# Another order of the attention's steps on every engine, and the experts picked in two lots

## The chip, the cores and the metric

The kernel runs on one core of a Trainium2 chip. The metric is device time in microseconds (us) from the first to the last instruction and what lies around them, as the median of several runs. The core has five engines that run their own instruction streams and wait for each other through semaphores: TensorE (PE in the rows; matmuls, with PEld for its weight loads), VectorE (DVE), ScalarE (ACT), GpSimd (POOL) and SyncE (SP, which here issues DMAs). TensorE's clock has two levels, shown as a granted clock of 0.50 (1.2 GHz) or 1.00 (2.4 GHz).

## The reference

A tower of three graph layers over 8192 frames (128 x 64) gives each frame, called a token here, 64 channels. Then come an attention block and a mixture of experts, each with a layer norm in front and a residual around it:

```python
h = _L0_tok_ref(x, ...)                       # 3 graph layers, mean over the nodes: [128, 64, 64]
h = h + attn(layernorm(h))                    # causal within 64 tokens, relu(logits)/row count, no softmax
h = h + ffn(layernorm(h))
# ffn:
gate_logits = xf @ Wg + bg                    # 8 experts
top_w, top_i = jax.lax.top_k(gate_logits, 2)
top_w = softmax(top_w)
w_dense = sum(one_hot(top_i) * top_w)
out = sum over e of w_dense[:, e] * (gelu(xf @ W1[e] + b1[e]) @ W2[e] + b2[e])
```

## The kernel before

The kernel has three stages. The tower loops over 205 steps of 40 frames and leaves `hbar` in SBUF. The attention then works on 16 quads; a quad is 512 tokens, four tiles of 128. The expert stage loops over the same 16 quads with 16 chunks each (8 experts, 2 halves). All operands of the last two stages lie in SBUF (in the tile that the rows call xs) or in PSUM (bank), so no row there is about a load.

**The attention is a software pipeline.** In phase p every engine works on four quads: `first` is quad p, `second` p-1, `third` p-2, `last` p-3 (before, also `after`, p-4). `phases()` runs phases 0 to 3, a hardware loop over phases 4 to 15, and phases 16 to 19 that drain. Each engine has its own `phase()`, and the order in which steps are written there is the order in which that engine runs them; an engine that waits holds back all that is written behind. A quad goes through these steps (lines of before):

- first: the h product on TensorE (L1251), VectorE's add into `hs` (L1049), statistics (L1008, L1011, L1014; `stats`), ScalarE's square root (L696), VectorE's four-instruction reciprocal root (L1021 to L1033; `root_steps`), and on POOL centre (L511), scale (L514) and, after ScalarE's copy to fp16 high parts (`hi`, L710), the low parts (`lo`, L554).
- second: TensorE turns xn over (L1258), ScalarE copies it out (`xt`, L685), TensorE's score product (L1263, L1264), ScalarE's `shi` (L700), VectorE's `slo` (L1064).
- third: logits and values on TensorE (L1268 to L1278), ScalarE's `attn` and `vo` (L690, L692), TensorE's context (L1286), VectorE's `h2` (L1073) and the second norm's statistics.
- last: the second norm as above (ScalarE L680, VectorE L1021 to L1033, POOL L511, L514, ScalarE hi L705, POOL lo L548), TensorE turns x2 over (L1258), ScalarE copies it to `xn2t` (L714), TensorE's gates (L1294), VectorE's gate add into `gl` (L1042). In before the gates and the gate add of a quad are done as `after`, one phase later.

The semaphores e_* belong to the first norm and the attention, f_* to the second norm.

**After the attention** VectorE picks each token's two best experts for all 64 tiles at once (L1097 to L1107, instructions of 512 columns), ScalarE takes the Exp of the gap of the two scores (L721), VectorE makes the weights (L1110 to L1116) and only then starts its part of the expert loop (`gelu_low`, L1125 and L1129; `weigh`, L1139). ScalarE's loop does Gelu (L730) and high parts (L735), TensorE the z products (L1332) and y products (L1350).

Of the kernel before, what the change touches and what calls it, by code (L numbers as in the profile page):

```python
# [36 lines left out]
P = 128  # L37
# [3 lines left out]
D = 64  # L41
# [59 lines left out]
def build(nc, dram, out):  # L101
    ctx = ExitStack()
    with ctx:
# [369 lines left out]
        def _(pool):  # L473
# [43 lines left out]
            def phase(quad):  # L517
                ahead = quad(-1)
                if ahead:
                    hb_copy(*ahead)  # L520
                first, last = quad(0), quad(3)
                if last:
                    n, k = last
                    done(pool, f_ag, n, QUAD)
                    free(pool, f_hi, n, 2)
                    free(pool, f_lo, n, 2)
                    center(n, k, x2, h2_of(n), norms[1]).then_inc(f_xc, 1)
                if first:
# [5 lines left out]
                if last:  # L534
                    n, k = last
                    done(pool, f_rs, n)
                    done(pool, f_xc, n)
                    scale(x2, norms[1], k).then_inc(f_xn, 1)
# [5 lines left out]
                if last:  # L544
                    n, k = last
                    done(pool, f_hi, n)
                    split = halves(x2hl[k % 2])
                    pool.tensor_tensor(split[:, :, 1, :], by_tile(x2[k % 2]), split[:, :, 0, :], ALU.subtract)\  # L548
                        .then_inc(f_lo, 1)
                if first:  # L550
                    n, k = first
# [54 lines left out]
        def _(act):  # L606
# [68 lines left out]
            def phase(quad):  # L675
                first, second, third, last = [quad(g) for g in range(4)]
                if last:
                    n, k = last
                    done(act, f_ve, n)
                    act.activation(norms[1][k]["rs"], norms[1][k]["ve"], ACT.Sqrt).then_inc(f_rt, 1)  # L680
                if second:
                    n, k = second
                    done(act, e_t, n)
                    free(act, e_v, n, 2)
                    act.activation(xt[k % 2], xbank(k)[:, 0:QTOK // 2].bitcast(F16), ACT.Copy).then_inc(e_xt, 1)  # L685
                if third:
                    n, k = third
# [13 lines left out]
                if last:  # L701
                    n, k = last
                    done(act, f_xn, n)
                    free(act, f_t, n, 2)
                    act.activation(halves(x2hl[k % 2])[:, :, 0, :], by_tile(x2[k % 2]), ACT.Copy).then_inc(f_hi, 1)  # L705
                if first:
# [3 lines left out]
                    act.activation(halves(xhl[k % 2])[:, :, 0, :], by_tile(xn[k % 2]), ACT.Copy).then_inc(e_hi, 1)  # L710
                if last:
                    n, k = last
                    done(act, f_t, n)
                    act.activation(xn2t[:, bass.ds(n * QTOK, QTOK)], xbank(k)[:, 0:QTOK // 2].bitcast(F16), ACT.Copy)\  # L714
                       .then_inc(f_x2t, 1)

# [28 lines left out]
        def _(v):  # L745
# [291 lines left out]
            def phase(quad):  # L1037
                first, second, third, last, after = [quad(g) for g in range(5)]
                if after:
                    n, k = after  # L1040
                    done(v, f_g, n)
                    v.tensor_tensor(gl[:, bass.ds(n * QUAD * E, QUAD * E)].rearrange("p (t e) -> p t e", e=E),  # L1042
                                    xbank(k)[:, QUAD * D:QUAD * D + QUAD * E].rearrange("p (t e) -> p t e", e=E),
                                    bg[:, :, :].broadcast_to([P, QUAD, E]), ALU.add).then_inc(f_gl, 1)
                if first:
# [4 lines left out]
                                    bias2[:, :].unsqueeze(1).broadcast_to([P, QUAD, D]), ALU.add).then_inc(e_hs, 1)  # L1050
                chains = []
                if last:
                    n, k = last
                    chains.append(root_steps(n, k, norms[1], f_rt, f_nw, f_rs))
                    for step in chains[0]:
                        step()
                if first:
                    n, k = first
# [7 lines left out]
                if first:  # L1066
                    n, k = first
                    for step in root_steps(n, k, norms[0], e_rt, e_nw, e_rs):
                        step()
                if third:  # L1070
# [5 lines left out]
                    stats(n, k, h2_of(n), norms[1], f_bs, f_ag, f_ve)  # L1076

            phases(v, phase)


# [6 lines left out]

            gl3 = gl.rearrange("p (t e) -> p t e", e=E)
            gl23 = gl2.rearrange("p (t e) -> p t e", e=E)
            same3 = same.rearrange("p (t e) -> p t e", e=E)  # L1090
            wd3 = wd.rearrange("p (t e) -> p t e", e=E)
            hit3 = hit.rearrange("p (t e) -> p t e", e=E)
            wide = lambda a: a.unsqueeze(2).broadcast_to([P, TILES, E])
            places = iotam.unsqueeze(1).broadcast_to([P, TILES, E])

            def pick_top(scores, value, hits):
                step(v.tensor_tensor(same3, scores, wide(value), ALU.is_equal))  # L1097
                step(v.tensor_tensor(same3, same3, places, ALU.mult))
                step(v.tensor_reduce(spot, same3, X, ALU.min))
                step(v.tensor_tensor(hits, places, wide(spot), ALU.is_equal))  # L1100

            done(v, f_gl, QUADS - 1)
            step(v.tensor_reduce(top1, gl3, X, ALU.max))
            pick_top(gl3, top1, wd3)
            step(v.scalar_tensor_tensor(gl2, wd, -3.0e38, gl, ALU.mult, ALU.add))
            step(v.tensor_reduce(top2, gl23, X, ALU.max))
            v.tensor_tensor(gap, top2, top1, ALU.subtract).then_inc(c_gap, 1)  # L1107
            pick_top(gl23, top2, hit3)
            v.wait_ge(c_exp, 1)
            step(v.tensor_scalar(den, egap, 1.0, None, ALU.add))  # L1110
            step(v.reciprocal(prob[:, 0:TILES], den))
            step(v.tensor_tensor(prob[:, TILES:2 * TILES], prob[:, 0:TILES], egap, ALU.mult))
            for k, dst in enumerate((wd3, hit3)):
                step(v.tensor_tensor(dst, dst, wide(prob[:, k * TILES:(k + 1) * TILES]), ALU.mult))
            step(v.tensor_tensor(wd, wd, hit, ALU.add))
            step(v.tensor_scalar(wds, wd, c["isy"], None, ALU.mult))  # L1116


# [36 lines left out]
        def _(pe):  # L1155
# [143 lines left out]
            def phase(quad):  # L1299
                first, second, third, last, after = [quad(g) for g in range(5)]  # L1300
                if after:
                    gates(*after)
                if first:
# [8 lines left out]
                if second:  # L1312
                    s_product(*second)
                if third:
                    context(*third)
                if last:
                    n, k = last
                    done(pe, f_lo, n)
                    turn_over(n, k, x2hl, f_t)

            phases(pe, phase)
# [90 lines left out]
```

## Time and profile before

| what | us |
|---|---|
| median of 3 runs | 2851.48 (2851.47 to 2852.22) |
| the profiled execution | 2850.78 |
| its span, first to last instruction | 2849.0 |
| tower | to about 2347 |
| set-up of the attention | 2350 to 2377 |
| attention, from VectorE's first add to the last gate add | 2377.33 to 2545.07 |
| picks and weights on VectorE | 2545.30 to 2557.17 |
| expert stage, from VectorE's first step | 2557.17 to 2849 |

A row of a timeline gives the start in us of the span, the duration, the engine, the line and the operation; brackets at its end give the idle time of the engine before it and what ended it.

### The profile page before, as it was taken

Reading aid. Unit: us, or ns where it says so; the run is one execution under the profiler, and the core shown is the slowest. Engines: PE = TensorE matmul, PEld = TensorE weight load, DVE = VectorE, ACT = ScalarE, POOL = GpSimd, SP = SyncE. Lnnn points to the kernel's source line nnn. Section 1 sums busy time; section 2 is a strip of 40 time slices with the busy share of each in tenths; the row PEclk is TensorE's granted clock in tenths of the full one; section 3 lists DMA queues with packets and bytes.
Section 4 is the critical chain, followed back from the end, with each engine's and each line's share of the span. In section 5 each row is a group of like instructions: output and inputs, shape, how many; then the busy total and the mean of one; then the engine's idle time right before and its main releaser. Section 6 shows DMA issues by size and latency. Waiting matters only on the chain.

```text
span 2849.0 us, 98352 instructions
## 1 busy us (share of the span) xinstructions
PE 2643.2 (93%) x29483; PEld 2152.9 (76%) x29483; DVE 2661.4 (93%) x5181; ACT 2545.1 (89%) x6119; POOL 1978.1 (69%) x2248
## 2 busy tenths in 40 slices
PE   0999999999999999999999999999999995768887
PEld 0888888888888888888888888888888874544444
DVE  7999999999999999999999999999999996559998
ACT  0999999999999999999999999999999982349998
POOL 0788887888878788787888878788787872422222
PEclk9999999999999999999999999999999995569999
DMA  6000000000000000000000000000000000000000
GB/s 143 10 10 10 10 10 10 10 10 10 10 10 10 10 10 10 10 10 10 10 10 10 9 10 10 10 10 10 10 10 10 10 7 1 0 1 6 7 7 10
DMA packets 150717, 34.59 MB, mean 12 GB/s; under 512 B 148299, under 2 KB 148811, under 8 KB 150567
## 3 DMA queue, kind: packets, MB, share of 16 engines
q1 hardware_dynamic: 149399, 33.69, 6.2%
q10 hardware_dynamic: 1296, 0.63, 0.1%
q8 instruction: 10, 0.16, 0.0%
q14 instruction: 12, 0.10, 0.0%
HBM read 9.87 MB, written 2.10 MB: 4 GB/s over the span
## 4 chain that ended last, share of the span: by engine, by line
PE 82%; issue 8%; POOL 4%; DVE 2%; ACT 1%; SPq 1%; DMA 1%; POOLq 0%; ACTq 0%; DVEq 0%
PE bank L1176 40%; PE bank L1192 28%; PE bank L1164 11%; POOL xs L580 2%; PE bank L1158 1%; DMA xcur<-xs 1%; PE bank L1251 1%; PE bank L1258 1%; PE bank L1273 0%; POOL xs L587 0%; SPq L420 0%; POOL xs L589 0%; POOL xs L514 0%; POOL xs L548 0%; ACT xs L714 0%
## 5 line engine op out<-in xcount | busy, mean ns | idle before, releaser
L478 POOL TENSOR_TENSOR ptlo<-pt,pthi 128x375 f16<-128x375 f32 x1640 | 1457.7, 900 | 472.6 <-ACT pthi L619 472.5
L1176 PE MATMUL bank<-ablk,h0hi 125*128 125x150 f16 (+1 forms) x9840 | 1294.1, 239 | 0.9 <-DVE h0lo L887 0.9
L1176 PE MATMUL bank<-ablk,h0lo 125*128 125x150 f16 (+1 forms) x4920 | 1129.3, 239 | 0.0
L887 DVE SCALAR_TENSOR_TENSOR h0lo<-bank,h0hi 125x384 f16<-125x384 f32 x1640 | 905.9, 552 | 68.1 <-ACT h0hi L614 11.4
L619 ACT ACTIVATE pt<-bank 128x375 f32<-128x375 f32 x1640 | 801.9, 489 | 75.8 <-PE bank L1176 3.1
L614 ACT ACTIVATE h0hi<-bank 125x384 f16<-125x384 f32 x1640 | 832.0, 507 | 15.4 <-PE bank L1164 15.4
L1176 PEld LDWEIGHTS bank<-ablk,h0hi 125*128 125x128 f16 x9840 | 839.2, 97 | 4.4 <-DVE h0lo L887 1.2
L619 ACT ACTIVATE pthi<-bank 128x375 f16<-128x375 f32 x1640 | 802.5, 489 | 0.0
L899 DVE SCALAR_TENSOR_TENSOR q<-bank,col,abar 128x375 f32<-128x375 f32 x1230 | 739.0, 601 | 1.0 <-PE bank L1192 0.9
L1164 PEld LDWEIGHTS bank<-w0b,yt 72*128 72x128 f16 x4920 | 400.4, 100 | 228.8 <-DMA yt<-ylo 66.0
L910 DVE TENSOR_REDUCE hbar<-q 128x750 f32 (+1 forms) x615 | 568.3, 924 | 0.2
L1164 PE MATMUL bank<-w0b,yt 72*128 72x128 f16 x4920 | 547.8, 219 | 11.3 <-DMA w0b<-w0x 11.0
L1192 PE MATMUL bank<-pthi,w1shi 128*128 128x375 f16 x1640 | 531.5, 324 | 1.3 <-POOL ptlo L478 1.3
L1192 PE MATMUL bank<-ptlo,w1shi 128*128 128x375 f16 x1640 | 528.7, 322 | 0.0
L1192 PE MATMUL bank<-pthi,w1slo 128*128 128x375 f16 x1640 | 527.5, 322 | 0.0
L1176 PEld LDWEIGHTS bank<-ablk,h0lo 125*128 125x128 f16 x4920 | 472.2, 96 | 2.7
L488 POOL TENSOR_TENSOR qaway<-h1away,abar 128x375 f32<-128x375 f32 x410 | 404.3, 986 | 0.0
L627 ACT ACTIVATE h1away<-bank,col 128x375 f32<-128x375 f32 x410 | 240.7, 587 | 0.0
L1192 PEld LDWEIGHTS bank<-ptlo,w1shi 128*128 128x128 f16 x1640 | 158.4, 97 | 104.0
L910 DVE TENSOR_REDUCE hbar<-qaway 128x375 f32 (+1 forms) x410 | 218.9, 534 | 0.0
L580 POOL TENSOR_TENSOR xs<-xs 128x512 f32<-128x512 f32 x48 | 60.7, 1265 | 213.8 <-DVE xs L1139 213.8
L1350 PEld LDWEIGHTS bank<-xs 128*128 128x128 f16 x3072 | 117.0, 99 | 121.9 <-DVE xs L1129 104.9
(227 smaller groups left out, 2188.7 us busy)
## 6 DMA issues: line engine op xcount, KB each, us to landing
yt<-yhi SPq DMA_DIRECT2D x816, 8.8 KB
yt<-ylo SPq DMA_DIRECT2D x816, 8.8 KB
xs<-in_x SPq DMA_DIRECT2D x20, 360.4 KB, 18.3
xcur<-xs SPq DMA_DIRECT2D x205, 35.2 KB, 2.2
out<-xs SPq DMA_DIRECT2D x16, 128.0 KB, 2.0
ew<-in_ew SPq DMA_DIRECT2D x3, 512.0 KB
bn1row<-in_bn1t ACTq DMA_DIRECT2D x1, 320.0 KB, 5.0
bn2row<-in_bn2t ACTq DMA_DIRECT2D x1, 160.0 KB, 7.1
```

The costliest lines, as they stand in the source:

```text
L478: pool.tensor_tensor(ptlo[:, s % PBUF, :], pt[:, s % PBUF, :], pthi[:, s % PBUF, :], ALU.subtract)\
L488: pool.tensor_tensor(qaway[:, k, :], h1away[:, :], abar[:, :, :].rearrange("p f u -> p (f u)"), ALU.mult).then_inc(away_q, 1)
L580: pool.tensor_tensor(part(0), part(0), part(k), ALU.add).then_inc(d_pool, 1)
L614: act.activation(h0hi[:, s % HBUF, :], bank[s % 2][0:BLOCK, 0:BLOCKS * C], ACT.Relu).then_inc(hi_done, 1)
L619: act.activation(dst[:, s % PBUF, :], bank[2 + s % 2][:, 0:GROUP], ACT.Copy, scale=PSCALE)\
L627: act.activation(h1away[:, :], bank[4 + s % 2][:, 0:GROUP], ACT.Relu, bias=cols["beta1"])\
L887: v.scalar_tensor_tensor(h0lo[:, s % HBUF, :], bank[s % 2][0:BLOCK, 0:BLOCKS * C], 0.0, h0hi[:, s % HBUF, :], ALU.max, ALU.subtract).then_ ...
L899: v.scalar_tensor_tensor(q[:, NEAR.index(s), :], bank[4 + s % 2][:, 0:GROUP], c["nbeta1"], abar[:, :, :].rearrange("p f u -> p (f u)"), AL ...
L910: v.tensor_reduce(frames, src[:, k:k + n, :].rearrange("p g (f u) -> p (g f) u", u=V), X, ALU.add)\
L1164: mm = pe.matmul(bank[s % 2][:, b * C:(b + 1) * C], yt[:, n:n + P], w0b[:, r * C:(r + 1) * C], start=True, stop=True, skip_group_check=True)
L1176: mm = pe.matmul(bank[2 + s % 2][:, c0:c0 + width], h[:, s % HBUF, b * C:(b + 1) * C], a[0:BLOCK, ABASE[b]:ABASE[b] + width], start=first, ...
L1192: mm = pe.matmul(bank[4 + s % 2][:, 0:GROUP], w[:, :], p[:, s % PBUF, :], start=(w is w1shi and p is pthi), stop=(p is ptlo))
```

## The change

Every engine's `phase()` gets another order, and nothing that is computed changes.

- ScalarE: `xt` first, then the last quad's root and `hi`, then `attn`, `vo`, the first quad's root, `shi`, `xn2t`, and the first quad's `hi`.
- VectorE: the last quad's root, the first quad's add, statistics and root in one piece, `slo`, `h2` with its statistics, and the gate add of the last quad (no `after` any more).
- POOL: the three steps of the last quad together, then the three of the first.
- TensorE: the turn of x2 stands before the context, the gates right behind it, in the same phase.
- The picks are split: the first 12 quads (`early`, 48 tiles, 384 columns) are picked inside the drain, the best after phase 16 and the second best after phase 17; the last 4 quads (`late`, 16 tiles, 128 columns) after the last gate add. The weights (`combine`) are made behind the third chunk of the expert loop, with the scale `isy` applied to 64 columns instead of 512.
- ScalarE's Gelu on a dummy tile ahead of the loop is gone, and TensorE's z products wait for the last gate add, not for the first instruction of the pick.

```diff
 # vector
             def phase(quad):
-                first, second, third, last, after = [quad(g) for g in range(5)]
...
+                first, second, third, last = [quad(g) for g in range(4)]
+                if last:
+                    n, k = last
+                    for step in root_steps(n, k, norms[1], f_rt, f_nw, f_rs):
+                        step()
                 if first:
                     n, k = first
                     done(v, e_h, n)
...
                     stats(n, k, hs[k], norms[0], e_bs, e_ag, e_ve)
+                    for step in root_steps(n, k, norms[0], e_rt, e_nw, e_rs):
+                        step()
                 if second:
...
-                if first:
-                    n, k = first
-                    for step in root_steps(n, k, norms[0], e_rt, e_nw, e_rs):
-                        step()
                 if third:
...
+                if last:
+                    n, k = last
+                    done(v, f_g, n)
...
+            early = slice(0, (QUADS - RING) * QUAD)
+            late = slice((QUADS - RING) * QUAD, TILES)
...
+            done(v, f_gl, QUADS - RING)
+            for p in range(QUADS, QUADS + RING - 1):
+                phase(lambda g, p=p: (p - g, (p - g) % RING) if p - g < QUADS else None)
+                if p == QUADS:
+                    pick_first(early)
+                if p == QUADS + 1:
+                    second_score(early)
+                    pick_top(gl23, top2, hit3, early)
 
             done(v, f_gl, QUADS - 1)
...
+            pick_first(late)
+            second_score(late)
             v.tensor_tensor(gap, top2, top1, ALU.subtract).then_inc(c_gap, 1)
...
+            pick_top(gl23, top2, hit3, late)
...
                     gelu_low(j, e)
+                    if not behind and e == 2:
+                        combine()
 # scalar, after the attention
-            act.wait_ge(c_dve, 14)
-            act.activation(egap, den, ACT.Gelu)
 # tensor, ahead of the z products
-            pe.wait_ge(c_dve, 1)
+            done(pe, f_gl, QUADS - 1)
```

ScalarE's stream, phase 16 of before (there is no first quad any more): root of the last quad, `xt`, `attn`, `vo`, `shi`, `hi` of the last quad, `xn2t`.

```order
L680 ACTIVATE xs<-xs 128x4
L685 ACTIVATE xs<-bank 128x512
L690 ACTIVATE xs<-bank 128x512
L692 ACTIVATE xs<-bank 128x256
L700 ACTIVATE xs<-bank 128x512
L705 ACTIVATE xs<-xs 128x4x64
L714 ACTIVATE xs<-bank 128x512
```

The same phase after: `xt` (L673), root and `hi` of the last quad (L677, L680), `attn` and `vo` (L685, L687), `shi` (L695), `xn2t` (L699).

```order
L673 ACTIVATE xs<-bank 128x512
L677 ACTIVATE xs<-xs 128x4
L680 ACTIVATE xs<-xs 128x4x64
L685 ACTIVATE xs<-bank 128x512
L687 ACTIVATE xs<-bank 128x256
L695 ACTIVATE xs<-bank 128x512
L699 ACTIVATE xs<-bank 128x512
```

The last quad's `hi` moved ahead of `attn`, `vo` and `shi`, so these now stand behind its wait for POOL.

VectorE's stream, phase 17 of before: gate add of quad 13, root of quad 14, `h2` and statistics of quad 15.

```order
L1042 TENSOR_TENSOR xs<-bank,bg 128x32
L1021 RECIPROCAL xs<-xs 128x4
L1025 SCALAR_TENSOR_TENSOR xs<-xs 128x4
L1029 TENSOR_TENSOR xs<-xs 128x4
L1033 SCALAR_TENSOR_TENSOR xs<-xs 128x4
L1073 SCALAR_TENSOR_TENSOR xs<-bank,share,xs 128x256
L1008 BN_STATS xs<-xs 128x6 x4
```

The same place after: gate add of quad 13 (L1054), the best of the early lot (L1072 to L1078), then the root of quad 14 (L1007 to L1019) and `h2` of quad 15 (L1047).

```order
L1054 TENSOR_TENSOR xs<-bank,bg 128x32
L1078 TENSOR_REDUCE xs<-xs 128x48
L1072 TENSOR_TENSOR xs<-xs 128x384
L1073 TENSOR_TENSOR xs<-xs 128x384
L1074 TENSOR_REDUCE xs<-xs 128x48
L1075 TENSOR_TENSOR xs<-xs 128x384
L1007 RECIPROCAL xs<-xs 128x4
L1011 SCALAR_TENSOR_TENSOR xs<-xs 128x4
L1015 TENSOR_TENSOR xs<-xs 128x4
L1019 SCALAR_TENSOR_TENSOR xs<-xs 128x4
L1047 SCALAR_TENSOR_TENSOR xs<-bank,share,xs 128x256
```

Five instructions of 384 columns came between the gate add of quad 13 and the root of quad 14; six more stand in the same way ahead of the root of quad 15.

TensorE's stream, end of phase 16 of before: score product, context, turn of x2, gates.

```order
L1264 MATMUL bank<-xs,mlo 128x512
L1286 MATMUL bank<-xs 128x64 x4
L1258 MATMUL bank<-ident,xs 128x128 x4
L1294 MATMUL bank<-ghw,xs 128x8
L1294 MATMUL bank<-glw,xs 128x8
```

The same place after: score product (L1265), turn of x2 (L1259), context (L1287), gates (L1295).

```order
L1265 MATMUL bank<-xs,mlo 128x512
L1259 MATMUL bank<-ident,xs 128x128 x4
L1287 MATMUL bank<-xs 128x64 x4
L1295 MATMUL bank<-ghw,xs 128x8
L1295 MATMUL bank<-glw,xs 128x8
```

The turn of x2 moved ahead of the context; in the loop the gates also moved ahead of the next phase's h product from behind its phase border.

## Rows read from the trace of the kernel before

**Rows 1.** Windows: busy us (count) of PE, PEld, DVE, ACT, POOL; clock; DMA

```profile
2380.00:2400.00 20.00, 14.30 (x81) 10.99 (x82) 10.59 (x57) 7.32 (x18) 8.42 (x14) 0.50 0.00 1
2460.00:2480.00 20.00, 14.30 (x99) 11.27 (x97) 9.96 (x58) 7.20 (x18) 8.36 (x14) 0.67 0.00 0
```

**Rows 2.** Chain of waits in the attention: start, us, engine and line

```profile
2404.30 1.94 PE bank L1251 x8
...
2473.67 0.61 POOL xs L514
...
2475.51 0.61 ACT xs L714
...
2517.87 1.94 PE bank L1251 x8
```

**Rows 3.** Timeline, quad 0 passing its first norm at the start

```profile
2377.33 0.42 DVE L1049 TENSOR_TENSOR xs<-bank,bias 128x256 f32<-128x256 f32 x1
...
2379.27 0.21 ACT L696 ACTIVATE xs<-xs 128x4 f32<-128x4 f32 x1 [13.02 <-DVE xs L1014]
2379.51 0.18 DVE L1021 RECIPROCAL xs<-xs 128x4 f32<-128x4 f32 x1 [0.27 <-ACT xs L696]
...
2380.36 0.61 POOL L514 TENSOR_TENSOR xs<-xs 128x256 f32<-128x256 f32 x1 [0.62 <-DVE xs L1033]
...
2381.00 0.42 ACT L710 ACTIVATE xs<-xs 128x256 f16<-128x256 f32 x1 [1.53 <-POOL xs L514]
2381.50 0.67 POOL L554 TENSOR_TENSOR xs<-xs 128x256 f16<-128x256 f32 x1 [0.53 <-ACT xs L710]
...
2382.22 0.61 PE L1258 MATMUL bank<-ident,xs 128*128 128x128 f16 x4 [12.30 <-POOL xs L554]
...
2382.86 0.60 ACT L685 ACTIVATE xs<-bank 128x512 f16<-128x512 f16 x1 [1.44 <-PE bank L1258]
2383.36 0.20 ACT L696 ACTIVATE xs<-xs 128x4 f32<-128x4 f32 x1
```

**Rows 4.** Timeline of several engines, phases 2 to 4

```profile
2388.53 0.61 PE L1258 MATMUL bank<-ident,xs 128*128 128x128 f16 x4 [2.37 <-POOL xs L554]
2388.93 0.63 PE L1268 MATMUL bank<-barred,ident_b 128*128 128x512 bf16 x1
...
2391.79 1.94 PE L1286 MATMUL bank<-xs 128*128 128x64 f32 x8
2393.52 1.91 PE L1251 MATMUL bank<-w2s,xs 128*128 128x64 f32 x8
...
2406.70 0.60 ACT L685 ACTIVATE xs<-bank 128x512 f16<-128x512 f16 x1 [3.13 <-PE bank L1258]
2408.88 0.38 ACT L692 ACTIVATE xs<-bank 128x256 f32<-128x256 f32 x1
2409.40 1.94 PE L1286 MATMUL bank<-xs 128*128 128x64 f32 x8 [0.17 <-ACT xs L692]
2411.54 0.48 DVE L1073 SCALAR_TENSOR_TENSOR xs<-bank,share,xs 128x256 f32 x1 [0.28 <-PE bank L1286]
2414.16 0.18 PE L1294 MATMUL bank<-ghw,xs 128*128 128x8 f16 x1 [0.92 <-ACT xs L714]
...
2414.79 0.45 PE L1251 MATMUL bank<-w2s,xs 128*128 128x64 f32 x1
```

**Rows 5.** Timeline of VectorE (and ScalarE's table load), picks to expert stage

```profile
2545.07 0.19 DVE L1042 TENSOR_TENSOR xs<-bank,bg 128x32 f32<-128x32 f32 x1 [3.65 <-PE bank L1294]
2545.30 0.69 DVE L1103 TENSOR_REDUCE xs<-xs 128x64 f32<-128x512 f32 x1
...
2550.36 0.23 DVE L1107 TENSOR_TENSOR xs<-xs 128x64 f32<-128x64 f32 x1
...
2550.99 1.28 ACT L725 ACT_TABLE_LOAD   x1
...
2557.17 0.75 DVE L1125 TENSOR_SCALAR xs<-bank,col 128x512 f16<-128x512 f32 x1
```

More of the change, by code:

```diff
@@ L527, in phase @@
                     center(n, k, x2, h2_of(n), norms[1]).then_inc(f_xc, 1)
+                    done(pool, f_rs, n)
+                    done(pool, f_xc, n)
+                    scale(x2, norms[1], k).then_inc(f_xn, 1)
+                    done(pool, f_hi, n)
+                    split = halves(x2hl[k % 2])
+                    pool.tensor_tensor(split[:, :, 1, :], by_tile(x2[k % 2]), split[:, :, 0, :], ALU.subtract)\
+                        .then_inc(f_lo, 1)
                 if first:
@@ L702, in phase @@
                     n, k = last
[L703 to L705 removed]
+                    done(act, f_t, n)
+                    act.activation(xn2t[:, bass.ds(n * QTOK, QTOK)], xbank(k)[:, 0:QTOK // 2].bitcast(F16), ACT.Copy)\
+                       .then_inc(f_x2t, 1)
                 if first:
@@ L1076, in phase @@
                     stats(n, k, h2_of(n), norms[1], f_bs, f_ag, f_ve)
-            phases(v, phase)
+                if last:
+                    n, k = last
+                    done(v, f_g, n)
+                    v.tensor_tensor(gl[:, bass.ds(n * QUAD * E, QUAD * E)].rearrange("p (t e) -> p t e", e=E),
+                                    xbank(k)[:, QUAD * D:QUAD * D + QUAD * E].rearrange("p (t e) -> p t e", e=E),
+                                    bg[:, :, :].broadcast_to([P, QUAD, E]), ALU.add).then_inc(f_gl, 1)
             n = [0]
@@ L1086, in step @@
                 v.wait_ge(c_dve, n[0])
[L1088 to L1100, printed above, removed]
+            gl3, gl23, same3, wd3, hit3 = [a.rearrange("p (t e) -> p t e", e=E) for a in (gl, gl2, same, wd, hit)]
@@ new lines, in wide, with pick_top @@
+            def wide(a, tiles):
+                return a[:, tiles].unsqueeze(2).broadcast_to([P, tiles.stop - tiles.start, E])
+            def pick_top(scores, value, hits, tiles):
+                places = iotam.unsqueeze(1).broadcast_to([P, tiles.stop - tiles.start, E])
+                step(v.tensor_tensor(same3[:, tiles], scores[:, tiles], wide(value, tiles), ALU.is_equal))
+                step(v.tensor_tensor(same3[:, tiles], same3[:, tiles], places, ALU.mult))
+                step(v.tensor_reduce(spot[:, tiles], same3[:, tiles], X, ALU.min))
+                step(v.tensor_tensor(hits[:, tiles], places, wide(spot, tiles), ALU.is_equal))
@@ new lines, in pick_first, with second_score, combine @@
+            def pick_first(tiles):
+                step(v.tensor_reduce(top1[:, tiles], gl3[:, tiles], X, ALU.max))
+                pick_top(gl3, top1, wd3, tiles)
+            def second_score(tiles):
+                step(v.scalar_tensor_tensor(gl23[:, tiles], wd3[:, tiles], -3.0e38, gl3[:, tiles], ALU.mult, ALU.add))
+                step(v.tensor_reduce(top2[:, tiles], gl23[:, tiles], X, ALU.max))
+            def combine():
+                v.wait_ge(c_exp, 1)
+                step(v.tensor_scalar(den, egap, 1.0, None, ALU.add))
+                step(v.reciprocal(den, den))
+                step(v.tensor_scalar(prob[:, 0:TILES], den, c["isy"], None, ALU.mult))
+                step(v.tensor_tensor(prob[:, TILES:2 * TILES], prob[:, 0:TILES], egap, ALU.mult))
+                for k, dst in enumerate((wd3, hit3)):
+                    step(v.tensor_tensor(dst, dst, wide(prob, slice(k * TILES, (k + 1) * TILES)), ALU.mult))
+                step(v.tensor_tensor(wds, wd, hit, ALU.add))
@@ new lines, in _ @@
+            early = slice(0, (QUADS - RING) * QUAD)
+            late = slice((QUADS - RING) * QUAD, TILES)
+            for p in range(RING):
+                phase(lambda g, p=p: (p - g, (p - g) % RING) if p >= g else None)
+            with v.Fori(1, QUADS // RING) as i:
+                for r in range(RING):
+                    phase(lambda g, r=r: (RING * i + (r - g), (r - g) % RING))
+            done(v, f_gl, QUADS - RING)
[6 more added lines that the diff above has]
+                    pick_top(gl23, top2, hit3, early)
@@ L1111, in _ @@
[L1111 to L1116, printed above, removed]
+            pick_top(gl23, top2, hit3, late)
             def gelu_low(j, e):
@@ L1299, in phase @@
             def phase(quad):
-                first, second, third, last, after = [quad(g) for g in range(5)]
-                if after:
-                    gates(*after)
+                first, second, third, last = [quad(g) for g in range(4)]
                 if first:
@@ L1319, in phase @@
                     turn_over(n, k, x2hl, f_t)
+                if third:
+                    context(*third)
+                if last:
+                    gates(*last)
             phases(pe, phase)
```

52 lines of the change are left out of this document (5 added, 47 removed).

## The prediction

> **What bounds the kernel now.** I read the page's slices first, then the windows of the stretches after the graph tower, then the chain of waits, then single instructions. The tower ends near 2347 us and the change does not touch it. The expert stage starts at 2557 us and keeps ScalarE and VectorE nearly full. The attention between them has no full engine: TensorE is busy 14.3 of 20 us, ScalarE and POOL 7 to 8 [rows 1]. So latency rules there. The chain goes round once per phase: TensorE, ScalarE, VectorE, POOL, TensorE, ScalarE, TensorE [rows 2]. The h product of quad 4 starts at 2404.30 and that of quad 15 at 2517.87 [rows 2]: 11 periods of 10.32 us. In one period the POOL scale of x2 (L514) waits for VectorE's root, which stands behind slo, which waits for ScalarE's shi; then come lo, the turn of x2, xn2t on ScalarE (L714) and the gates [rows 2]. In short, the last quad's norm runs after everything else of its phase, and the next phase waits for its gates. After the last gates VectorE picks the experts alone: first gate add 2545.07, first expert step 2557.17, 12.1 us [rows 5].
>
> **The change part by part.** I time one phase of the new order from its h product, with hand-offs taken from single instructions at the lower clock.
>
> *Steady phase.* Now the last quad's norm comes early. h product to xt on ScalarE: 2406.70 - 2404.30 = 2.40 [rows 2, 4]. ScalarE takes its next instruction 0.50 after xt began (2382.86 to 2383.36 [rows 3]); that is now the root of the last quad, at 2.90. From root to turn the start of the stage shows every hop once, with nothing in the way: ScalarE root 2379.27, VectorE 2379.51, POOL scale 2380.36, ScalarE hi 2381.00, POOL lo 2381.50, TensorE 2382.22 [rows 3], 2.95 in all. Turn of x2 at 5.85; context 0.40 later (2388.53 to 2388.93 [rows 4]) at 6.25; gates 1.73 later (2391.79 to 2393.52, context to what follows [rows 4]) at 7.98; next h product 0.63 later (2414.16 to 2414.79 [rows 4]) at 8.61. TensorE's loop at the lower clock is thus 8.61 us against 10.32.
>
> What is late next: VectorE now holds the first quad's h add behind the last quad's root (it could start at 2.4, it starts at about 3.9 = 2.90 + 2379.51 - 2379.27 + 0.85 at most). Queued behind are its statistics and, through them, ScalarE's root, POOL's three steps and the next turn of xn. That loop is xt to root 0.50, root and its hand-on 1.09 at most, h add to next root 1.94 (2377.33 to 2379.27), root to turn 2.95, turn to xt 0.64 (2382.22 to 2382.86) [rows 3]: 7.1 us at most. The third loop is the last norm itself: root to turn 2.95, turn to context 0.40, context to h2 2.14 (2409.40 to 2411.54 [rows 4]), h2 to root as h add to root, 1.94: 7.4 us. Both are below 8.61, so TensorE's loop sets the period while the clock is low, and about 7.1 is the floor whatever the clock. On ScalarE, hi of the last quad waits for POOL with attn, vo, the first root and shi queued behind it; TensorE's context waits for attn and vo. hi starts at 2.90 + 1.73 = 4.63 and is 0.42 long [rows 3], attn takes 0.50 of ScalarE as xt does, vo ends 0.38 after it begins [rows 4]: 5.93, and the context may start at 6.25. The wait is covered with 0.3 us to spare; without that cover each us counts fully.
>
> *The clock.* It decides where between 8.61 and 7.1 the period falls. The granted clock is 0.50 (1.2 GHz) at 2380 to 2400 and 0.67 on average at 2460 to 2480, which only a mix with 1.00 (2.4 GHz) gives [rows 1]. TensorE is busy 14.3 of 20 us, 7.4 us of a period of 10.32; in 8.61 that leaves 1.2 us idle instead of 2.9. What runs after a dense stretch (turn, context, gates, next h product) is now all on its loop, so a full clock there pays. I take the middle of the two ends, 7.85, since the trace shows both levels in this stage. The Trainium skill, "TensorE: Matmul & The Clock Gate", section "Why this matters for your kernels", advises dense matmul work without long idle gaps to hold the full clock; by it the denser phase would sit at the floor. The trace agrees only half: the stretch 2380 to 2400 has TensorE busy 14.3 of 20 us and still 0.50 [rows 1]. That outcome is the second rival.
>
> *Filling.* Turn of xn of quad 1 stood at 2388.53 [rows 4] because VectorE put slo before the root; in the new order the root goes on when ScalarE is done (2383.36 + 0.24 + 0.85 + 0.64 + 0.50 + 0.72 = 2386.3). Gain 2.2 us, carried to the h product of quad 3 (2393.52 becomes 2391.3).
>
> *Twelve periods* from the h product of quad 3 to that of quad 15: 2517.87 - 2393.52 = 124.35 before, 12 x 7.85 = 94.2 after: -30.1 (ends: 12 x 8.61 = 103.3, -21.0; 12 x 7.1 = 85.2, -39.1).
>
> *Draining, where the change costs.* Before, the last gate add follows the h product of quad 15 by 2545.07 - 2517.87 = 27.2 us. After, by the same hops: context (13) 6.25, h2 (13) 2.14 later at 8.39, root (13) 1.94 later at 10.33, turn of x2 (13) 2.95 later at 13.3 (that of xn of quad 15 is through by then), context (14) 13.7, h2 (14) 15.8, its statistics and the gate add done 18.0. Here VectorE does the first pick of the early lot, 5 instructions of 384 columns. A 512-column one is spaced 0.72 (2545.30 to 2550.36 for seven), a 64-column one 0.26 (0.23 and the 0.03 between two [rows 5]), so 384 columns give about 0.59: 2.9 us. The root of quad 14, which TensorE needs, stands behind it: 20.9, turn 23.6 (2.71 from VectorE's root [rows 3]), context (15) 24.0, h2 (15) 26.2, gate add 28.3. Then 6 more instructions, 3.5 us, ahead of the root of quad 15: 31.8, turn 34.5, and from turn to gate add 0.64 to ScalarE [rows 3], 0.61 there [rows 2] and about half a us for the gates: 36.3. That is +9.1 us: 6.4 from the two picks, the rest because attn of quad 15 now waits behind hi of quad 14 on ScalarE. Two contexts at the full clock would take about 1.5 off: +7.5 to +10.
>
> *Picks and combine.* After the last gate add (0.23), 7 instructions of 128 columns at 0.33 (same line) are 2.3, then gap: at 2.5 instead of 5.3. Exp 0.26 later, Gelu's table 0.37 after that (2550.99, 1.28 long [rows 5]): the first Gelu can begin at 4.4, and VectorE's first expert step one ScalarE pass later (0.60 over 512 columns [rows 4], taken as 0.8) at 5.2 instead of 12.1. Removing the early dummy Gelu costs nothing, as the table then loads right after Exp in both. The combine, three instructions at 0.72 and four of 64 columns at 0.26 or, for the reciprocal, more, is 3.2 to 3.5 us, say 3.5, now behind the third chunk on VectorE. All of it counts if VectorE sets the pace (gain 12.1 - 5.2 - 3.5 = 3.4); ScalarE, ahead of it, would gain 5. I take -4.
>
> *Sum* against the profiled execution's 2850.78: -2.2 - 30.1 + 9.1 - 4.0 = -27.2, so 2823.6; the median lies 0.7 higher: 2824.3, say 2825.
>
> **The rivals.** (1) The clock stays at 1.2 GHz through the attention: -2.2 - 21.0 + 9.1 - 4 = -18.1, 2833. For it: the window at 2380; against it: the one at 2460 [rows 1]. (2) Full clock on the loop throughout: -2.2 - 39.1 + 7.6 - 5 = -38.7, 2813. (3) Slower: the two norms fall in series. The place is VectorE, where the first quad's root now stands ahead of slo and h2. If ScalarE delivers that root after context is done (it has about 2.4 us to spare: 6.0 against 8.4), h2 and the last norm start only then, and a period becomes h add to next turn, 1.94 + 2.95, plus the last loop, 7.4: 12.3 us. Twelve of them give +23, with the rest +26: 2878. It decides from a delay of 2.4 us. No row here shows a hand-off of such a length, so it is unlikely. (4) No real change: each of some ten hand-offs on the loop costs 0.15 more than at the start of the stage, the period stays at 10.1, and the shorter pick pays for the longer drain: -2.2 - 3 + 9 - 4, about 2851.
>
> **How the numbers follow.** Forecast, a clock that alternates: 0.52 (2818 to 2830). Clock low, 2833: 0.26. Clock full, 2813: 0.14. No change: 0.05. Slower: 0.03. The range reaches from the full-clock case to the low one with its drain and combine at their dear ends (2833 + 2.5) and 0.3 us more per period: 2813 to 2839. About 0.2% is what a measurement can tell from no change, here 5.7 us. Faster by more: 0.92; within: 0.05; slower: 0.03.
>
> **What would show it.** h products 7 to 8.6 us apart; POOL's scale of x2 some 4 us after the h product; the last gate add about 36 us after the last h product, with VectorE's 384-column rows just ahead of the roots of quads 14 and 15; the first Gelu about 4.4 us after the last gate add; combine covered in part by ScalarE's run-ahead. I am wrong if the h products stay over 10 us apart, if the picks fall into gaps of the drain, or if the first expert round loses what the shorter pick gained.

## The result and the profile after

| what | before | after |
|---|---|---|
| median (us) | 2851.47 (2847.66 to 2852.22, 5 runs) | 2837.59 (2834.86 to 2840.89, 5 runs) |
| span of the profiled execution | 2849.0 | 2835.8 |

The ratio is 0.9956, with a 95% interval of 0.9944 to 0.9967. So the kernel is faster by 13.9 us by the medians, and 26.5 had been forecast. The time lies in the range (2813 to 2839), near its upper end.

The two spans split as follows. The stages start at the first turn of xn (2382.22 before, [rows 3]; 2383.36 after) and end at the end of the span. The forecast stands beside them.

| stretch | before | after | difference | forecast |
|---|---|---|---|---|
| first turn to h product of quad 3 | 11.30 | 9.07 | -2.2 | -2.2 |
| to h product of quad 15 | 124.35 | 94.53 | -29.8 | -30.1 |
| to the last gate add | 27.20 | 33.78 | +6.6 | +9.1 |
| to VectorE's first expert step | 12.10 | 5.29 | -6.8 | -6.9 |
| to the end of the span | 291.8 | 309.8 | **+17.9** | at most +3.5 |

With the start, which was 1.1 us later in this execution, that is -13.2, the difference of the spans. Four of the five stretches came out within 2.5 us of the forecast. The fifth, which was to grow by the combine alone, is some 14 us too long.

**The attention.** The windows of after that answer to [rows 1] (busy us and count of PE, PEld, DVE, ACT, POOL, then the clock):

```profile
2380.00:2400.00 20.00, 14.80 (x87) 11.65 (x87) 11.95 (x67) 7.92 (x21) 10.42 (x17) 0.50 0.01 1
...
2460.00:2480.00 20.00, 16.42 (x127) 13.52 (x127) 13.26 (x76) 9.80 (x25) 11.35 (x19) 0.67 0.00 0
```

Every engine does more per 20 us, and in these two windows the granted clock is the same as before. (From 2400 to 2440 it is 0.66 to 0.68 against 0.50, but experiment 2 below, which has the old order, shows 0.66 there too.) TensorE's timeline of after, which answers to the h products of [rows 2]:

```profile
2392.43 1.91 PE L1252 MATMUL bank<-w2s,xs 128*128 128x64 f32 x8
...
2398.25 0.60 PE L1259 MATMUL bank<-ident,xs 128*128 128x128 f16 x4 [0.92 <-POOL xs L533]
2398.64 1.91 PE L1287 MATMUL bank<-xs 128*128 128x64 f32 x8
2400.35 0.21 PE L1295 MATMUL bank<-ghw,xs 128*128 128x8 f16 x1
...
2400.61 1.95 PE L1252 MATMUL bank<-w2s,xs 128*128 128x64 f32 x8
...
2414.33 1.06 PE L1287 MATMUL bank<-xs 128*128 128x64 f32 x8
...
2416.14 1.88 PE L1252 MATMUL bank<-w2s,xs 128*128 128x64 f32 x8
...
2486.96 1.09 PE L1252 MATMUL bank<-w2s,xs 128*128 128x64 f32 x8
```

Quads 3 to 15 take 94.53 us, 7.88 each. In the phase that starts at 2392.43 TensorE waits once, 0.92 us for x2's low parts (L1259). The gates (L1295) follow the context without a wait; before, they waited 0.92 us for `xn2t` (2414.16 in [rows 4]). The context (L1287) takes 1.91 us at the low level of the clock and 1.06 at the high one. The period that ends with the slow context shown is 8.18 long (2392.43 to 2400.61), the one with the fast context 7.35 (2408.79 to 2416.14).

**The drain.** VectorE's timeline of after, whose last gate add answers to the first row of [rows 5]:

```profile
2502.46 0.54 DVE L1078 TENSOR_REDUCE xs<-xs 128x48 f32<-128x384 f32 x1
...
2505.40 0.18 DVE L1007 RECIPROCAL xs<-xs 128x4 f32<-128x4 f32 x1
...
2510.47 0.48 DVE L1047 SCALAR_TENSOR_TENSOR xs<-bank,share,xs 128x256 f32<-128x256 f32 x1 [4.30 <-PE bank L1287]
...
2512.44 0.89 DVE L1082 SCALAR_TENSOR_TENSOR xs<-xs 128x384 f32<-128x384 f32 x1
...
2516.32 0.18 DVE L1007 RECIPROCAL xs<-xs 128x4 f32<-128x4 f32 x1
...
2520.74 0.19 DVE L1054 TENSOR_TENSOR xs<-bank,bg 128x32 f32<-128x32 f32 x1 [3.66 <-PE bank L1295]
...
2526.03 0.75 DVE L1124 TENSOR_SCALAR xs<-bank,col 128x512 f16<-128x512 f32 x1 [1.41 <-ACT bank L716]
```

The two early picks stand right ahead of the roots of quads 14 and 15 (L1007) and take 2.94 and 3.88 us. Right behind each root VectorE is idle for 4.30 and 3.66 us.

**The expert stage.** ScalarE's table loads, grouped by line, in after:

```profile
L716 ACT ACT_TABLE_LOAD x16 | 20.5, 1283 | 0.3
```

and in before, where L725 is the idle Gelu whose load [rows 5] show:

```profile
L725 ACT ACT_TABLE_LOAD x1 | 1.3, 1283 | 0.0
```

L716 is the Gelu *inside* the expert loop, and its table is loaded 16 times, once a round. Before, no load stood in the loop. ScalarE's timeline of after, at the seam of two rounds:

```profile
2545.84 0.69 ACT L721 ACTIVATE xs<-bank,col 128x512 f16<-128x512 f32 x1
2546.55 1.28 ACT L716 ACT_TABLE_LOAD   x1
2547.85 2.09 ACT L716 ACTIVATE bank<-bank,eb,col 128x512 f32<-128x512 f32 x3
```

The table is Gelu's already; the load is done again all the same. The first of the 16 stands where the forecast had put it, right behind the Exp, with the first Gelu 4.40 us after the last gate add:

```profile
2523.48 0.35 ACT L711 ACTIVATE xs<-xs,col 128x64 f32<-128x64 f32 x1 [1.92 <-DVE xs L1115]
2523.85 1.28 ACT L716 ACT_TABLE_LOAD   x1
2525.14 2.09 ACT L716 ACTIVATE bank<-bank,eb,col 128x512 f32<-128x512 f32 x3
```

POOL's last step of a round (L579 in after, L587 in before) shows what a round takes. After:

```profile
2553.44 0.73 POOL L579 TENSOR_TENSOR xs<-xs 128x256 f32<-128x256 f32 x1 [0.18 <-POOL xs L572]
...
2572.12 0.73 POOL L579 TENSOR_TENSOR xs<-xs 128x256 f32<-128x256 f32 x1 [0.17 <-POOL xs L572]
```

Before:

```profile
2580.89 0.73 POOL L587 TENSOR_TENSOR xs<-xs 128x256 f32<-128x256 f32 x1 [0.18 <-POOL xs L580]
...
2598.56 0.73 POOL L587 TENSOR_TENSOR xs<-xs 128x256 f32<-128x256 f32 x1 [0.17 <-POOL xs L580]
```

18.68 us against 17.67: 1.0 us a round. Windows of 200 us in this stage (same columns as above), first after, then before:

```profile
2600.00:2800.00 200.00, 159.36 (x2438) 88.72 (x2438) 183.34 (x269) 198.44 (x300) 56.44 (x54) 1.00 0.03 7
```

```profile
2620.00:2820.00 200.00, 164.87 (x2572) 94.59 (x2569) 191.15 (x284) 194.82 (x307) 59.00 (x56) 1.00 0.03 7
```

ScalarE, the fourth figure, went from 194.8 to 198.4 of 200 us, while VectorE fell from 191.2 to 183.3: ScalarE sets the pace, and it spends part of its time on the table.

The order in which ScalarE's instructions stand in the program says the same (instructions on registers are left out). After:

```
L711 ACTIVATE xs<-xs,col 128x64
L723 UNCONDITIONAL_BRANCH
L723 ISA
L716 ACT_TABLE_LOAD
L716 ACTIVATE bank<-bank,eb,col 128x512
```

Before:

```
L721 ACTIVATE xs<-xs,col 128x64
L725 ACT_TABLE_LOAD
L725 ACTIVATE xs<-xs 128x64
L737 UNCONDITIONAL_BRANCH
L737 ISA
L730 ACTIVATE bank<-bank,eb,col 128x512
```

The branch and the ISA instruction are the head of the loop. With Exp as the last function ahead of it, the loop's own Gelu carries the load. With the idle Gelu ahead of it, the load stands outside.

### The profile page after: what moved, and what is told of

The parts are those of the page before. It is cut to its first block, busy times and chain, and to the rows that moved or that the text cites. A ratio compares the mean times of both kernels' runs of the same rounds, so it can differ in the third digit from the quotient of the medians.

```text
span 2835.8 us, 98367 instructions
## 1 busy us (share of the span) xinstructions
PE 2634.9 (93%) x29483; PEld 2141.3 (76%) x29483; DVE 2664.4 (94%) x5192; ACT 2563.5 (90%) x6133; POOL 1980.7 (70%) x2248
## 4 chain that ended last, share of the span: by engine, by line
PE 82%; issue 9%; POOL 4%; DVE 2%; SPq 1%; DMA 1%; ACT 1%; POOLq 0%; DVEq 0%; ACTq 0%
PE bank L1177 40%; PE bank L1193 28%; PE bank L1165 11%; POOL xs L572 2%; PE bank L1159 1%; DMA xcur<-xs 1%; PE bank L1252 1%; PE bank L1287 1%; PE bank L1259 0%; POOL xs L579 0%; SPq L420 0%; POOL xs L581 0%; POOL xs L514 0%; POOL xs L533 0%; SPq L446 0%
```

## The experiments

In all of them the reference's values are computed in full; added instructions are idle ones. Each was timed beside the kernel before on the same chip; before's median there was 2849.7 to 2850.8 us.

**1. The idle Gelu put back ahead of the loop.**

```diff
 act.activation(egap, gap, ACT.Exp, scale=cols["kgi"]).then_inc(c_exp, 1)
+act.activation(ofin[:, 0:TILES], gap, ACT.Gelu)
```

> The changed kernel with one line added: an idle Gelu of 64 columns on ScalarE right behind the Exp of the weights, ahead of the expert loop. Nothing else. Theory (the Gelu table is now loaded in every one of the 16 expert rounds, since its load stands inside the loop): the load leaves the loop, the rounds go back from 18.69 us to about 17.69, fifteen rounds later the end is some 15.0 us earlier than the changed kernel's 2837.6, that is 2822 to 2823, and the first expert step stays where it is. Rival (the rounds are longer because VectorE and ScalarE meet the expert loop in another phase after the picks in two lots, and the load lies beside other work): 2836 to 2838, with rounds still at 18.6 to 18.7.

Measured: 2821.5 us (2819.18 to 2826.99), ratio to before 0.9896 (0.9881 to 0.9911). That is 16.1 us less than the changed kernel for one instruction more. Its table loads and a round's end:

```profile
L712 ACT ACT_TABLE_LOAD x1 | 1.3, 1283 | 0.0
```

```profile
2556.88 0.73 POOL L579 TENSOR_TENSOR xs<-xs 128x256 f32<-128x256 f32 x1 [0.18 <-POOL xs L572]
...
2574.56 0.73 POOL L579 TENSOR_TENSOR xs<-xs 128x256 f32<-128x256 f32 x1 [0.17 <-POOL xs L572]
```

One load at the idle Gelu (L712), none in the loop, and rounds of 17.68 us. From VectorE's first expert step to the end it takes 295.8 us (2529.38 to 2825.2), 14.0 less than after. The other 4.0 of the 17.9 us are left, with the combine as their likely cause (see "Gate add to first expert step and combine" below).

**2. The same from the other side: before without its idle Gelu.**

```diff
-act.wait_ge(c_dve, 14)
-act.activation(egap, den, ACT.Gelu)
```

> The kernel before with only its idle Gelu and that Gelu's wait removed (two lines), with its old order and old picks. Theory (the place of the table load): the load goes into the expert loop, each round grows from 17.69 to about 18.69 us, and the kernel takes 14 to 16 us longer than before: about 2866. Rival (the load is hidden, as the prediction's part on the picks supposed when it put its price at nothing): 2851, rounds at 17.69.

Measured: 2865.12 us (2863.19 to 2867.72), ratio 1.0053 (1.0039 to 1.0066): 14.3 us slower than the 2850.8 beside it. In this kernel, too, the load went into the loop (L728 is the Gelu there):

```profile
L728 ACT ACT_TABLE_LOAD x16 | 20.5, 1283 | 0.3
```

Its rounds take 18.66 us. So the price is the same 14 us in the old order and in the new one, and the new order, the picks and the combine have no part in it. The rival, a hidden load, falls with both runs.

**3. Two loads a round**, to have the price of a load by itself. At the head of each round of experiment 1's kernel:

```diff
+act.activation(attn[0][:, 0:TILES], gap, ACT.Exp)
 for e in range(CHUNKS):
```

> The first experiment's kernel with an idle Exp of 64 columns (into a buffer that is free by then) at the head of each of the 16 expert rounds, so that each round has two table loads, Exp's and Gelu's again. Theory (a load costs the 1.28 us that its row shows, and a round has 0.28 us of slack on ScalarE): 2 times 1.28 + 0.35 for the Exp - 0.28 = 2.6 us for a round, 16 rounds, 42 us slower than the first experiment's: about 2863. Rival (a switch costs about 2.66 us with the draining around it, as the Trainium skill's page ScalarE: Activation LUTs, section What ACT_TABLE_LOAD costs, measures it): 5.3 + 0.35 - 0.28 = 5.4 us a round, 86 us, about 2907.

Measured: 2864.88 us (2863.23 to 2866.5), 43.4 us above experiment 1, against 42 by the theory and 86 by the rival. The rounds show it without the spread of the runs, 20.24 us each against 17.68:

```profile
2577.60 0.73 POOL L579 TENSOR_TENSOR xs<-xs 128x256 f32<-128x256 f32 x1 [0.17 <-POOL xs L572]
...
2597.84 0.73 POOL L579 TENSOR_TENSOR xs<-xs 128x256 f32<-128x256 f32 x1 [0.17 <-POOL xs L572]
```

ScalarE's timeline at the head of a round:

```profile
2589.41 1.28 ACT L725 ACT_TABLE_LOAD   x1
2590.70 0.26 ACT L725 ACTIVATE xs<-xs 128x64 f32<-128x64 f32 x1
2590.96 1.28 ACT L717 ACT_TABLE_LOAD   x1
```

A load costs its 1.28 us and no more: the instructions follow each other with at most 0.02 us between them, and two loads with an Exp of 0.26 make 2.82 us, of which a round shows 2.56. A single load costs a round 1.0 us and not 1.28. The rest goes into a wait that ScalarE has in each round when no load is there: 11 times and 4.0 us in all from 2600 to 2800 in before, not once there in after. In before:

```profile
2597.13 0.75 ACT L730 ACTIVATE bank<-bank,eb,col 128x512 f32<-128x512 f32 x1 [0.36 <-PE bank L1332]
```

**4. The order of the steps alone.** The kernel before with the new order on all engines, but the old picks, the old place of the combine, and the idle Gelu. (The gates are in the step of their rows here, as in the changed kernel; the expectation names them among the unchanged parts by mistake, so this run does not tell them from the rest of the order.)

> The kernel before with the new order of the attention's steps alone, on all engines; gates, picks, weights, combine and the idle Gelu stand as in the kernel before. Theory (the order alone carries the gain of the attention, periods of 7.85 us in place of 10.36, a drain as long as before, an expert stage as before): the last h product comes about 32 us earlier than before, the end too: 2818 to 2820 us. Rival (part of the shorter period comes from the gates being taken in the step of their rows, or from the drain being shorter): 2825 or more.

Measured: 2820.18 us (2819.46 to 2822.03), ratio 0.9895 (0.9878 to 0.9911). That is what experiment 1 gives with everything. The order, gates included, carries the whole gain. The picks in two lots and the moved combine bring nothing as they stand. In the profiles of experiment 1 and of this kernel, 6.7 us less from gate add to experts (5.44 against 12.10) are more than paid back by 5.4 in the drain (35.0 against 29.6) and 4.7 in the expert stage (295.8 against 291.1). The execution profiled for experiment 1 was the longest of its four (2826.99 us); the medians lie 1.3 apart.

**5. ScalarE's order alone put back.** Experiment 1's kernel, with ScalarE's steps as before (the second norm's root first, `hi` of x2 behind shi, `xn2t` last).

> The first experiment's kernel with ScalarE's steps of the attention alone put back into the order of the kernel before (the second norm's square root first, the copy of its high half after the softmax's steps); all other engines keep the new order. Theory (the high half's copy, now right behind its norm, carries a part of the shorter period): the period rises from 7.85 to 8.8 to 9.0, twelve times, so 11 to 14 us slower than the first experiment's: 2832 to 2836. Rival (ScalarE is idle half of the time, so its order carries nothing and VectorE's and TensorE's carry it all): 2821.5 as without.

Measured: 2845.68 us (2843.63 to 2847.88), 24.2 above experiment 1. Counted from the first turn of xn, the last h product comes at 124.4 us (135.7 before, 103.9 in experiment 1): without ScalarE's part, the new order of the other engines gets 11 of the 32 us. The direction is as expected and the size was twice that: 9.68 us a period ((2504.98 - 2398.45) / 11) where 8.8 to 9.0 had been expected. (What the expectation calls the softmax's steps are `attn`, `vo` and `shi`.) TensorE's timeline of one phase:

```profile
2443.94 0.40 PE L1262 MATMUL bank<-ident,xs 128*128 128x128 f16 x4 [1.74 <-POOL xs L533]
...
2446.31 0.18 PE L1298 MATMUL bank<-ghw,xs 128*128 128x8 f16 x1 [1.08 <-ACT xs L706]
```

The gates wait 1.08 us for `xn2t` again (L706), which stands behind ScalarE's `hi` of the phase's first quad. The other part stands in the first of these rows: the turn of x2 waits 1.74 us for POOL's low parts, against 0.92 in after (2398.25), and POOL had itself waited 4.06 us there for ScalarE's late `hi` of x2 (its row at 2443.21). The two make 1.9 us, about the 1.8 by which the period grew (9.68 against 7.90).

**6. The early picks put behind the roots**, in VectorE's waits of the drain. Experiment 1's kernel with this edit, in short form:

```diff
-if p == QUADS: pick_first(early)
-if p == QUADS + 1: second_score(early); pick_top(gl23, top2, hit3, early)
+early_pick = {QUADS + 1: first pick, QUADS + 2: second score and pick}
+phase(..., early_pick.get(p))        # run behind root_steps of `last`
```

> The first experiment's kernel, with the two early lots of picks put behind the roots of quads 14 and 15 on VectorE instead of ahead of them, where VectorE then waits anyway (3.66 to 4.30 us each time in the changed kernel's trace). Theory (the roots wait for the early picks): the drain from the last h product to the last gate add falls from 33.8 us to 27 to 29 and the kernel is 5 to 7 us faster than the first experiment's: about 2816. Rival (TensorE or ScalarE sets the drain and the early picks cost nothing where they are): the same time as the first experiment's, 2822.

Measured: 2816.89 us (2814.95 to 2817.68), ratio 0.9881 (0.9866 to 0.9896), 4.6 less than experiment 1; the longest of its executions is below the shortest of experiment 1 (2819.18). VectorE's timeline:

```profile
2507.44 0.48 DVE L1050 SCALAR_TENSOR_TENSOR xs<-bank,share,xs 128x256 f32<-128x256 f32 x1 [1.84 <-PE bank L1291]
...
2514.46 0.19 DVE L1057 TENSOR_TENSOR xs<-bank,bg 128x32 f32<-128x32 f32 x1 [0.25 <-PE bank L1299]
```

The idle times fell from 4.30 and 3.66 us to 1.84 and 0.25: the picks now fill them. The drain is 29.0 us (2485.43 to 2514.46) against 35.0 in experiment 1.

**7. One lot.** Experiment 1's kernel with all 64 tiles picked after the last gate add.

> The first experiment's kernel with all 64 tiles picked in one lot after the last gate add, none early. The combine stays in the expert stage. Theory (early picks cost 6.8 us in the drain because the roots wait for them; the late lot, four times as wide, costs about 4.4 us more ahead of the experts): 2 to 3 us faster than the first experiment's, about 2820. Rival (the early picks are hidden): the drain keeps its 33.8 us, and the kernel is 4 us slower, about 2827.

Measured: 2818.03 us (2816.89 to 2819.24), 3.5 less than experiment 1, though the executions of the two just touch (2819.24 and 2819.18). The drain falls to 28.2 us (2483.98 to 2512.22) and the way from gate add to first expert step grows to 8.3 (2512.22 to 2520.55), together 3.9 us less than in experiment 1. Picking in two lots where the change puts the first one is worse than not splitting at all.

**8. TensorE's clock.** Experiment 1's kernel with two idle matmuls of 128x512 a phase, ahead of the wait for x2's low parts:

```diff
+if third:
+    for _ in range(2):
+        pe.matmul(xbank(k)[:, :]..., ident_b[:, :], barred..., start=True, stop=True, ...)
 done(pe, f_lo, n)
 turn_over(n, k, x2hl, f_t)
```

> The first experiment's kernel with two idle matmuls of 128x512 put into every attention phase where TensorE waits for the low half of a quad (their output is overwritten by the gates' turn). It asks what TensorE's clock is worth here. Theory (the period is a chain through several engines, of which about 0.4 us hangs on the clock): the granted clock of the stretch 2400 to 2480 rises from 0.6 to 0.7 to above 0.8 and the period falls from 7.85 to about 7.4, 12 times 0.45 us, so 5 us faster than the first experiment's 2821.5, about 2816. Rival (the clock does not rise and TensorE's chain only gets the two matmuls' 0.4 to 0.9 us longer): 5 to 10 us slower, 2827 to 2832.

Measured: 2813.31 us (2811.23 to 2816.38), 8.2 less than experiment 1, where about 5 had been expected. Windows of experiment 1, then of this kernel:

```profile
2460.00:2480.00 20.00, 16.57 (x123) 13.06 (x122) 12.82 (x74) 8.83 (x24) 10.18 (x18) 0.60 0.00 1
```

```profile
2460.00:2480.00 20.00, 16.03 (x155) 12.07 (x153) 15.03 (x84) 10.40 (x27) 11.90 (x20) 0.92 0.00 0
```

The clock went from 0.60 to 0.92 in this window, and from 0.63 to 0.83 in the one before it. Quads 3 to 15 take 7.28 us each (2391.74 to 2479.06) instead of 7.90 (2394.09 to 2488.91).

**9. The same two idle matmuls in the kernel before.**

> The kernel before with the same two idle matmuls a phase, in TensorE's wait for the low half of the last quad (1.75 to 1.80 us there), its order unchanged. It asks whether the clock alone would have brought part of the new order's gain. Theory (the old chain goes through the TensorE steps once per period too, so a faster clock shortens it as in the new order, 0.5 to 0.6 us of 10.32): 6 to 7 us faster, 2844 to 2845. Rival (in the old order TensorE's steps on the chain are short, or its second wait in the phase lets the clock fall again): 2851 or up to 5 us slower.

Measured: 2849.22 us (2846.02 to 2852.9), ratio 0.9998 (0.9989 to 1.0007): no change. The expectation missed. Its window:

```profile
2460.00:2480.00 20.00, 15.20 (x106) 11.42 (x105) 10.21 (x60) 6.70 (x18) 8.27 (x14) 0.67 0.00 0
```

The clock is 0.67, as in [rows 1], and the period 10.30 us ((2515.57 - 2391.95) / 12). TensorE still waits twice a phase, 1.4 us for x2's low parts (2472.74) and 0.91 for `xn2t` (2474.04), where the new order mostly waits once. So the same two matmuls lift the clock in the new order only; which of the two waits keeps it low here was not tried apart. What the clock is worth in the old order can be read in before: a period of 10.44 us at 0.50 (2425.24 to 2435.68) and of 10.24 at 0.67 (2497.40 to 2507.64).

**10. Together.** Experiment 6's kernel with two idle matmuls a phase, and with four. (What the expectation calls the third experiment is number 6 here, and its sixth is number 8.)

> The third experiment's kernel (idle Gelu ahead of the expert loop, early picks behind the roots) with the two idle matmuls a phase of the sixth. Theory (the gain of the clock and the gain of the drain lie one after the other and add up): 2816.9 less the 8.2 us of the sixth against the first, 2808 to 2810. Rival (VectorE with the picks or TensorE with the clock already set the drain, so that they share a part): 2811 to 2814.

> As the one before, with four idle matmuls a phase in place of two. Theory (TensorE still waits in each phase with two, and four keep the clock up in the stretches where it still falls, 0.74 to 0.85): 1 to 3 us faster than with two, 2806 to 2808. Rival (they are still in TensorE's way when the low half arrives, 0.4 us a phase): 3 to 5 us slower, 2812 to 2814.

Measured: 2808.56 us (2805.87 to 2809.42), ratio 0.9852 (0.9836 to 0.9867), with two; 2805.83 us (2805.47 to 2806.61), ratio 0.9844 (0.9831 to 0.9857), with four. The gains of experiments 6 and 8 add up. With four, TensorE's clock is at its upper level from 2400 to 2480; a window of that stretch:

```profile
2460.00:2480.00 20.00, 16.35 (x165) 12.25 (x165) 15.37 (x88) 9.92 (x28) 11.93 (x20) 1.00 0.00 0
```

Quads 3 to 15 take 6.95 us each (2392.56 to 2476.00). By the medians this is the fastest version tried, 31.8 us under the changed kernel; the executions with two and with four overlap.

## Why the prediction was right and where it was wrong

**The step that failed** is in the part on picks and combine: "Removing the early dummy Gelu costs nothing, as the table then loads right after Exp in both." It costs 14 us: the last part of the time is 14.0 shorter with it (experiment 1), and before is 14.3 slower without it (experiment 2). The sentence looked at where the first load is in time, and there it was right: in after the load starts right after the Exp, and the first Gelu 4.40 us after the last gate add, as forecast. What it missed is that an instruction's place in the program also decides whether it is run once or 16 times. The profile of before had the hint: three table loads in all, the last at the idle Gelu's own line, none at the loop's Gelu. The Trainium skill, "ScalarE activation tables: per-element evaluation and per-set limits", section "Table sets in the compiler and the runtime", says that the back end places the loads per block; the 16 loads at L716 agree with that. With the idle Gelu put back the time is 2821.5 (2819.18 to 2826.99), against a forecast of 2825.

**The load's price** is 1.28 us, less what slack there is. The Trainium skill, "ScalarE: Activation LUTs", section "What ACT_TABLE_LOAD costs", gives 1283 ns for the load, which every row here shows, and 2.66 us for a switch with draining. Experiment 3 speaks against the larger figure in this loop: two switches and an Exp make a round 2.56 us longer (20.24 against 17.68).

**The filling and the twelve periods** came out as worked, -2.2 and -29.8 for -2.2 and -30.1. The middle of the two ends (7.85) was taken because both levels of the clock were in the trace; 7.88 was measured. Experiments 8 and 10 show that the clock does move the period: 7.28 at a clock of 0.74 to 0.92, 6.95 at 1.00, a little below the floor of 7.1 that was called "at most". The slow end, though, was 0.4 us too long. In the phase from 2392.43, at a clock of 0.50, each step comes within 0.06 us of the forecast, up to the gates 7.92 us after the h product (7.98 forecast). But the next h product follows 0.26 us behind them (2400.35 to 2400.61), and 0.63 had been put down from a phase whose gates had waited. So the slow period is 8.18 us and not 8.61, and the middle of the measured ends is 7.6. That 7.88 fell so near to 7.85 is in part luck: the clock stayed nearer its lower level (0.59 to 0.72 from 2400 to 2500) than a middle supposes.

**The drain** costs because the early picks stand ahead of the two roots; experiment 6 shows that 6.0 us go when they stand behind them (6.4 were forecast). In the changed kernel the picks took 6.8 us (2.94 and 3.88). The whole term was +6.6 there and +7.8 in experiment 1, against +9.1. The steps ahead of the first pick took 15.5 us (2486.96 to 2502.46) where 18.0 had been put down; the contexts of quads 13 and 14 in them took 1.06 us each, and that of quad 15 later 1.91, so this is the case of two contexts at the full clock, for which +7.5 was the lower end.

**Gate add to first expert step and combine**: 5.29 us for 5.2. The combine takes 3.5 us of VectorE (2529.79 to 2533.3 in after). In experiment 1 the expert stage is 4.0 us longer than before, and nearly all of it arises in the first round, where the combine stands: POOL's last step of that round (L579, L587 in before) comes 27.5 us after VectorE's first step (2529.38 to 2556.88), against 23.7 in before (2557.17 to 2580.89). So the combine seems to count in full; it was not moved alone. This term is nearer -2.7 than the -4 taken.

**The rivals.** The clock was not low throughout (rival 1): its period of 8.61 did not come. That its 2833 is nearer the result than the forecast is luck, as the 14 us of the loads took back what the shorter period had gained. The full clock (rival 2) did not come by the order itself. The Trainium skill, "TensorE: Matmul & The Clock Gate", section "Why this matters for your kernels", advises dense matmul work. The runs agree in part: from 2460 to 2480 TensorE is busier in after than before (16.42 us of 20 against 14.30) at the same clock of 0.67, and only experiment 10, at 1.00, has the period that this rival went by (6.95 us for 7.1). The norms in series (rival 3) and an unchanged period (rival 4) are ruled out by 7.88.

## What to carry to other kernels

- Before an instruction is called idle and removed, ask what the compiler hangs on it. Ahead of a loop on ScalarE, the last function should be one of the loop's own table; count table loads per line, since 16 at a line in the loop are 16 times 1.28 us of ScalarE.
- Work put into a drain belongs behind the instruction that the next engine waits for: the same picks lengthen the drain by 6.8 us ahead of the roots and by 0.8 behind them (35.0 and 29.0 us, against 28.2 with none).
- In a stage bound by hand-offs, one engine's order can hold back most of what the others could gain (ScalarE's 24 us here), so reorder them together.

## What had not been expected of the hardware

Useless work on TensorE made the kernel faster. Two idle matmuls a phase in TensorE's wait of the new order raised the granted clock from about 0.6 to between 0.74 and 0.92 and took 8.2 us off; four, in the best version, held it at 1.00 from 2400 to 2480 us and took off 2.7 more by the medians. In the old order two did nothing, at 0.67. And a table load is done again in each round although the table has not changed, at 1.28 us, with at most 0.02 us ahead of it or behind.
